# Weight loads in parts, a later clearing of the row table, and weight pieces spread over other stages

## The diff under test

The weights of sa, ffn, xa1 and la are loaded as 4, 4, 3 and 3 column parts. From sequence 4 of xa0 on, one part (or the whole of `four` or `ssm`) follows each sequence's own loads; the rest goes between the pieces of sa. The clearing of `x_rows` and the first two piece loads move behind xa0. The 96 pieces are divided anew: sa 36 -> 24, ffn 6 -> 0, xa1 34 as before, ssm 0 -> 5, la 20 -> 18, ahead of the scatter 0 -> 2, behind it 0 -> 4, between the row additions of the expert blocks 0 -> 9.

```diff
--- before.py
+++ after.py
@@ -348,7 +348,8 @@
         loads = {"x": ["x"], "x_rest": ["x_rest"], "const": ["const"], "xa0_keys": ["xa0_keys"], "xa0": ["xa0"], "sa": ["sa"], "ffn": ["ffn"], "ssm": ["four", "ssm"],
                  "late": ["xa1", "la", "moe"]}
         load_sems = {name: sem(f"loaded_{name}") for name in loads}
-        loaded = {a: (load_sems[name], 16 * len(of)) for name, of in loads.items() for a in of}
+        parts_of = {"sa": 4, "ffn": 4, "xa1": 3, "la": 3}
+        loaded = {a: (load_sems[name], 16 * sum(parts_of.get(b, 1) for b in of)) for name, of in loads.items() for a in of}
         ctx_loaded = [sem(f"ctx_loaded{s}") for s in range(2)]
         gpt_loaded = [sem(f"gpt_loaded{s}") for s in range(2)]
         w_split = sem("w_split")
@@ -394,11 +395,14 @@
         PREV = {"xa0": "ln", "sa": "xa0", "ffn": "sa", "xa1": "ffn", "ssm": "xa1", "rope": "ssm", "la": "rope"}
         ORDER = ["ln", "xa0", "sa", "ffn", "xa1", "ssm", "rope", "la", "moe"]
         RUN = ORDER
-        SA_PIECES = 3 * INNER_STEPS
-        XA1_PIECES = SA_PIECES + 6
+        XA1_PIECES = 2 * INNER_STEPS
         XA1_STEPS = SEQS + 1
-        LA_PIECES = XA1_PIECES + 2 * XA1_STEPS
-        LA_EXTRA = EXPERTS * PIECES - LA_PIECES - INNER_STEPS
+        SSM_PIECES = XA1_PIECES + 2 * XA1_STEPS
+        SSM_STEPS = (1, 3, 7, 8, 9)
+        LA_PIECES = SSM_PIECES + len(SSM_STEPS)
+        LA_EXTRA = 6
+        ROUTE_PIECES = LA_PIECES + INNER_STEPS + LA_EXTRA
+        BLOCK_PIECES = ROUTE_PIECES + 2
         w_parts, x_rows = t["w_parts"], t["x_rows"]
 
 
@@ -418,6 +422,12 @@
                     sp.sem_inc(counter, CREDIT)
             sp.sem_inc(credited, 1)
 
+            def load_part(name, j):
+
+                n = W[name]["whole"].shape[1]
+                cut = [n * i // parts_of.get(name, 1) for i in range(parts_of.get(name, 1) + 1)]
+                sp.dma_start(W[name]["whole"][:, cut[j]:cut[j + 1]], t[name][:, cut[j]:cut[j + 1]]).then_inc(loaded[name][0], 16)
+
             def load_context(st, b):
 
                 hold(sp, G[st]["c_split"], b - 1)
@@ -452,6 +462,9 @@
                         sp.wait_ge(piece_split, c - 1)
                     sp.dma_start(piece_in[:, (c % 2) * PIECE:(c % 2 + 1) * PIECE], t["w"][c, :, :])\
                       .then_inc(piece_loaded[c % 2], 16)
+
+            early_parts = [("sa", j) for j in range(4)] + [("ffn", j) for j in range(4)] + [("four", 0), ("ssm", 0), ("xa1", 0), ("xa1", 1)]
+            late_parts = [("xa1", 2)] + [("la", j) for j in range(3)] + [("moe", 0)]
 
             if "xa0" in RUN:
                 for b in range(2):
@@ -466,18 +479,8 @@
                     if b + 3 < SEQS:
                         load_context("xa0", b + 3)
                     load_gp_turned(b)
-                    if 5 <= b < 9:
-                        name = ("sa", "ffn", "four", "ssm")[b - 5]
-                        sp.dma_start(W[name]["whole"], t[name]).then_inc(loaded[name][0], 16)
-                    if b == 10:
-                        sp.wait_ge(zeroed, 1)
-                        sp.dma_start(x_rows.rearrange("(b p) n -> p b n", p=BLOCK),
-                                     zeros.unsqueeze(1).broadcast_to([BLOCK, BLOCKS, ROW])).then_inc(cleared, 16)
-                    if b == 12:
-                        load_piece(0)
-                        load_piece(1)
-            for name in ("xa1", "la", "moe"):
-                sp.dma_start(W[name]["whole"], t[name]).then_inc(loaded[name][0], 16)
+                    if b >= 4:
+                        load_part(*early_parts[b - 4])
 
             def pass_piece(c):
 
@@ -489,8 +492,15 @@
             hold(sp, G["xa0"]["c_split"], SEQS)
             for b in range(2):
                 load_context("xa1", b)
+            load_piece(0)
+            load_piece(1)
             for c in range(XA1_PIECES):
                 pass_piece(c)
+                if c % 4 == 0 and c // 4 < len(late_parts):
+                    load_part(*late_parts[c // 4])
+            sp.wait_ge(zeroed, 1)
+            sp.dma_start(x_rows.rearrange("(b p) n -> p b n", p=BLOCK),
+                         zeros.unsqueeze(1).broadcast_to([BLOCK, BLOCKS, ROW])).then_inc(cleared, 16)
             for k in range(XA1_STEPS):
                 if k == 0:
                     load_context("xa1", 2)
@@ -515,15 +525,19 @@
             sp.sem_inc(sp_passed, 1)
             load_expert(0)
             load_expert(1)
+            for c in range(SSM_PIECES, LA_PIECES):
+                pass_piece(c)
             announce_expert(0)
             announce_expert(1)
-            for c in range(LA_PIECES, EXPERTS * PIECES):
+            for c in range(LA_PIECES, ROUTE_PIECES):
                 pass_piece(c)
 
             hold(sp, G["la"]["summed_up"], TILES)
             sp.dma_start(t["out"][0:TOKENS, :].rearrange("(i p) n -> p i n", p=P),
                          x[:, :].rearrange("p (i n) -> p i n", n=D)).then_inc(x_stored, 16)
             sp.dma_start(t["out"][TOKENS:TOKENS + P, :], x[:, 0:D]).then_inc(x_stored, 16)
+            for c in range(ROUTE_PIECES, BLOCK_PIECES):
+                pass_piece(c)
             hold(sp, G["la"]["xt"], TILES)
             sp.wait_ge(cleared, 16)
             load_expert(2)
@@ -531,6 +545,8 @@
             sp.wait_ge(scattered, 16 * 2 * TILES)
             for b in (FAST, 0, 1, FAST + 1, 2, FAST + 2, FAST + 3):
                 sp.dma_start(block_in[:, b, :], x_rows[b * BLOCK:(b + 1) * BLOCK, :]).then_inc(rows_in[b], 16)
+            for c in range(BLOCK_PIECES, EXPERTS * PIECES):
+                pass_piece(c)
             for s in range(2):
                 sp.wait_ge(piece_stored[s], 16 * EXPERTS * PIECES // 2)
             sp.wait_ge(routed, 2)
@@ -1631,7 +1647,7 @@
                         own = row_part(i).bitcast(F16)[:, 0:2 * D]
                         pool.tensor_tensor(own[:, D:], xn[:, :], own[:, 0:D], ALU.subtract).then_inc(g["row_lo"].sem, 1)
                     if st == "sa":
-                        pieces = range(3 * k, 3 * k + 3)
+                        pieces = range(2 * k, 2 * k + 2)
                     else:
                         first = LA_PIECES + k + min(k, LA_EXTRA)
                         pieces = range(first, first + 1 + (k < LA_EXTRA))
@@ -1682,15 +1698,10 @@
                 pool.sem_inc(tables, 1)
                 chain.restart()
 
-                for c in range(SA_PIECES, SA_PIECES + 2):
-                    split_piece(c % 2, c // 2)
                 for i in range(TILES):
                     hold(pool, G["ffn"]["rstd"], i)
                     inverse_root(G["ffn"], i, 1, mv_pair[:, 2 * (i % 4) + 1:2 * (i % 4) + 2], "stats", "rstd",
                                  rstd_pair[:, i % 4:i % 4 + 1])
-                    if i < 4:
-                        c = SA_PIECES + 2 + i
-                        split_piece(c % 2, c // 2)
                     if i in (4, 6):
                         cross("xa1", opening=(i - 4) // 2)
                     chain.restart()
@@ -1740,10 +1751,15 @@
                                      rstd_pair[:, i % 4:i % 4 + 1], omega)
                     if live(k, 3, TILES):
                         join_turns(k - 3)
+                    if k in SSM_STEPS:
+                        c = SSM_PIECES + SSM_STEPS.index(k)
+                        split_piece(c % 2, c // 2)
                     chain.restart()
             if "la" in RUN:
                 inner("la")
 
+            for c in range(ROUTE_PIECES, BLOCK_PIECES):
+                split_piece(c % 2, c // 2)
             hold(pool, G["la"]["row_lo"], TILES)
             pool.wait_ge(cleared, 16)
             pool.wait_ge(routed, 3)
@@ -1751,6 +1767,8 @@
                 for rank in range(2):
                     pool.indirect_dma_start(x_rows[:, :], bass.IndirectOffsetOnAxis(ap=slots[:, 2 * i + rank:2 * i + rank + 1], axis=0),
                                             row_part(i), None).then_inc(scattered, 16)
+            for c in range(BLOCK_PIECES, BLOCK_PIECES + 4):
+                split_piece(c % 2, c // 2)
             pool.wait_ge(x_stored, 32)
             for b in range(BLOCKS):
                 pool.wait_ge(out_taken, b + 1)
@@ -1758,6 +1776,8 @@
                     pool.wait_ge(added, 16 * b)
                 pool.indirect_dma_start(t["out"][:, :], bass.IndirectOffsetOnAxis(ap=row_of[:, b % 4:b % 4 + 1], axis=0),
                                         block_out[:, b % 2, :], None, compute_op=ALU.add).then_inc(added, 16)
+                for c in range(BLOCK_PIECES + 4 + 4 * b, min(BLOCK_PIECES + 8 + 4 * b, EXPERTS * PIECES)):
+                    split_piece(c % 2, c // 2)
 
 
         @block.vector
```

## The computation

```python
x = x + _L0_xattn_ref(_layernorm(x), ctx, ctx, group_prob, mask, ...)   # cross attention: softmax(qk + mask) * group_prob
x = x + _L0_attn_ref(_layernorm(x), ...)                                # self attention, 16 heads
x = x + _L0_ffn_ref(_layernorm(x), ...)                                 # eight experts, all computed for every token
x = x + _L1_xattn_ref(_layernorm(x), ctx, ...)                          # second cross attention
x = x + _L1_attn_ref(_layernorm(x), ...)                                # state-space layer
x = x + _L1_ffn_ref(_layernorm(x), ...)                                 # attention, then the experts:
def moe(x, router_w, router_b, W1, b1, W2, b2, W3, b3):
    topv, topi = jax.lax.top_k(x @ router_w + router_b, 2)
    h = (x @ W2[e] + b2[e]) * silu(x @ W1[e] + b1[e])                   # per expert e
    return weighted sum over the two chosen experts of (h @ W3[e] + b3[e])
```

## Baseline

| what | before |
|---|---|
| median of 3 runs | 916.59 us (915.09 to 918.97) |
| profiled execution: time, span | 913.25 us, 911.3 us |
| TensorE busy | 794.5 us (87%) |
| VectorE busy | 532.9 us (58%) |
| ScalarE busy | 428.8 us (47%) |
| GpSimd busy | 467.2 us (51%) |
| mean granted TensorE clock | 0.978 |
| gp load (64 KB), median from issue to landing | 3.0 us |
| x_rows clearing (2,990 KB), the same | 11.4 us |
| sa weights (1,797 KB) and ffn weights (2,068 KB), the same | 8.7 and 9.4 us |

### Profiler output for the unedited kernel

How to read it: one execution, slowest core, us unless ns; L and a number is a source line. 1 busy time by engine, 2 the same in 40 slices (tenths; PEclk the granted TensorE clock), 3 DMA queues, 4 the chain that set the end, 5 groups by cost and what they waited for, 6 DMA issues and landing times.

```text
span 911.3 us, 22535 instructions
## 1 busy us (share of the span) xinstructions
PE 794.5 (87%) x7777; PEld 586.4 (64%) x7777; DVE 532.9 (58%) x1449; ACT 428.8 (47%) x1495; POOL 467.2 (51%) x673
## 2 busy tenths in 40 slices
PE   5898978799988988899998868787689999999996
PEld 4676756688866435677776657676565665665664
DVE  4676858568763444678887576699453342332332
ACT  2777757345552432566667112587412333333322
POOL 6675645365656874987774268556744112111112
PEclk9999989999998999999999999999889999999999
DMA  6137452364555132665545520424373375156112
GB/s 216 54 120 227 137 154 61 146 180 124 165 152 173 47 92 70 183 183 157 163 109 154 195 83 1 140 70 119 94 249 109 82 246 173 25 164 173 19 13 24
DMA packets 65613, 115.00 MB, mean 126 GB/s; under 512 B 6368, under 2 KB 22496, under 8 KB 64992
## 3 DMA queue, kind: packets, MB, share of 16 engines
q1 hardware_dynamic: 59120, 106.29, 37.6%
q0 software_dynamic: 4080, 5.15, 3.4%
q10 hardware_dynamic: 2304, 2.13, 0.9%
HBM read 78.99 MB, written 34.55 MB: 125 GB/s over the span
## 4 chain that ended last, share of the span: by engine, by line
PE 59%; DVE 16%; ACT 10%; issue 6%; POOL 4%; DMA 3%; SPq 1%; POOLq 0%; DVEq 0%; another core or an unknown queue 0%; ACTq 0%
ACT probs L1333 6%; PE ps L997 6%; PE ps L678 5%; PE ps L1158 5%; PE ps L1160 4%; PE ps L1159 4%; PE ps L694 3%; DVE probs L1861 2%; PE ps L556 2%; PE ps L1182 2%; PE ps L718 2%; PE ps L1170 2%; PE ps L1184 2%; PE ps L1183 2%; PE ps L576 2%
## 5 line engine op out<-in xcount | busy, mean ns | idle before, releaser
L1759 POOL DMA_INDIRECT out_x<-vbuf,kbuf x23 | 35.9, 1560 | 176.0 <-ACT vbuf L1450 170.1
L1526 POOL TENSOR_TENSOR piece_out<-piece_in,piece_out 128x512 f16<-128x512 f32 x96 | 114.7, 1195 | 7.7
L2334 DVE TENSOR_TENSOR probs<-ps,ctx_t 128x512 f32<-128x512 f32 x46 | 29.6, 686 | 127.2 <-PE ps L1160 127.2
L678 PE MATMUL ps<-pack_const,probs 128*128 128x128 f32 x512 | 75.2, 279 | 5.4 <-issue 3.1
L1525 POOL CAST piece_out<-piece_in 128x512 f16<-128x512 f32 x96 | 61.2, 637 | 34.5 <-DMA w_parts<-piece_out 33.9
L678 PEld LDWEIGHTS ps<-pack_const,probs 128*128 128x128 f32 x512 | 57.6, 142 | 22.1 <-issue 15.8
L1158 PE MATMUL ps<-arena,qbuf 128*128 x184 | 70.0, 380 | 1.3 <-ACT qbuf L1443 1.3
L556 PE MATMUL ps<-ones 128*128 128x256 f16 x455 | 61.0, 292 | 10.2 <-DMA pack_const<-in_const 9.6
L1159 PE MATMUL ps<-arena,qbuf 128*128 x184 | 69.7, 379 | 0.0
L1160 PE MATMUL ps<-arena,qbuf 128*128 x184 | 69.7, 379 | 0.0
L1274 ACT ACTIVATE probs<-probs,mx 128x256 f32<-128x256 f32 x128 | 63.1, 498 | 7.3 <-DVE mx L1861 7.3
(11 more groups left out here) (321 smaller groups left out, 2168.8 us busy)
## 6 DMA issues: line engine op xcount, KB each, us to landing
piece_in<-in_w SPq DMA_DIRECT2D x96, 256.0 KB, 3.0
w_parts<-piece_out SPq DMA_DIRECT2D x96, 256.0 KB, 3.3
arena<-w_parts SPq DMA_DIRECT2D x8, 3072.0 KB, 12.7
ctx_t<-in_ctx SPq DMA_DIRECT2D x32, 256.0 KB, 3.0
x_rows<-arena SPq DMA_DIRECT2D x1, 2990.0 KB, 11.4
qbuf<-x_rows ACTq DMA_DIRECT2D x16, 130.0 KB, 2.5
arena<-in_ffn SPq DMA_DIRECT2D x1, 2068.0 KB, 9.4
mask_i<-in_mask SPq DMA_DIRECT2D x32, 64.0 KB, 2.8
```

Source lines behind the costliest of these rows:

```text
L678: last = pe.transpose(AB[:, o:o + P], pr[:, 2 * c + n, kt * P:(kt + 1) * P], ident)
L1526: pool.tensor_tensor(both[:, PIECE:], src, both[:, 0:PIECE], ALU.subtract).then_inc(piece_split, 1)
```

## On the chip

Run time went up by 0.53%.

| what | before | after |
|---|---|---|
| median of 20 runs each | 915.06 us (908.87 to 918.97) | 920.74 us (914.96 to 924.44) |
| ratio to before, 95% interval | | 1.0053 (1.0037 to 1.0069) |
| span of the profiled execution | 911.3 us | 919.7 us |
| TensorE busy, mean granted clock | 794.5 us, 0.978 | 796.9 us, 0.971 |
| GpSimd busy | 467.2 us | 462.6 us |

A forecast was written before the change was run, and what follows sets the result against it. Three places of the chain of waits, each set by something other than TensorE's own work, were taken to matter; -14 - 4 - 0.5 + 5.8 + 1 = -11.7 us gave 905 us, between 897 and 914 us.

The forecast's parts named there:

- The last 13 pieces beside the expert blocks: Expert blocks: GpSimd mostly idle, fourth expert's load delayed perhaps 10 us within slack; 1 us together with two pieces ahead of scatter.
- strongest way to the other side: Last pieces hold back fourth expert's weights and additions, blocks wait 10 to 15 us, first-stage contention; about 920 us, slower 0.05.
- The first cross attention: Loads in parts and later clearing make two held-up small loads ordinary ones with slack: -4, -9 and -1 us.
- the slower clock: First cross attention, behind the second gap: 1 us taken off.
- The second stall: First cross attention, behind the row table's clearing: issue and landing took 12.6 us; 9 us taken off.
- the first stall: First cross attention, load of gp behind a 1,797 KB weight load: 6.97 us against median 3.0; 4 us taken off.
- The end of self attention: Last variance waits for GpSimd, held by pieces and a store; two pieces a step instead of three give about 4 us.
- The feed-forward stage: Six pieces leaving it run beside TensorE's own work: gain 0 to 1 us, -0.5 in the sum.
- The state-space stage: Three of five new pieces fall into steps where GpSimd is the chain, 555 to 571 us: +5.8 us, charged in full.
- The two pieces ahead of the scatter: Fit into 11.5 us in which GpSimd is idle there; 1 us together with the last 13 pieces.

## Afterwards

### Why the prediction was wrong

The main cause: the last 13 weight pieces, now split beside the expert blocks, stand in SyncE's program ahead of the load of the fourth expert's weights, and hold it back by 18 us measured from the first expert matmul (from 45.9 us behind it to 64.1). TensorE then waits 12.9 us in one piece and runs the first matmuls behind the wait at half clock. With that load issued ahead of the last five pieces, and all the pieces still split beside the blocks, the kernel took 907.24 us instead of 920.74, and the blocks 236.1 us instead of 249.7. Here is the idle time and the clock behind it, in the timeline of TensorE after (start us, us, what; the first matmul that needs the fourth expert's weights):

```profile
748.52 0.60 PE L1174 MATMUL ps<-arena,qbuf 128*128 x1 [12.88 <-SPq L559]
748.92 0.63 PE L1175 MATMUL ps<-arena,qbuf 128*128 x1
749.34 0.63 PE L1176 MATMUL ps<-arena,qbuf 128*128 x1
...
753.41 0.38 PE L1174 MATMUL ps<-arena,qbuf 128*128 x1
```

In the kernel before, the first matmuls that need these weights:

```profile
742.20 0.39 PE L1158 MATMUL ps<-arena,qbuf 128*128 x1
742.42 0.38 PE L1159 MATMUL ps<-arena,qbuf 128*128 x1
```

Before, they follow each other at 0.22 us; after the wait at 0.42 us, the lower of the two levels (1.2 instead of 2.4 GHz), for 5 us, which costs another 2.3 us. Between 736 and 760 us the granted clock is 0.72, where before it was 1.00. The Trainium skill, "TensorE: Matmul & The Clock Gate", Part 1, describes such a cold stretch with issue gaps almost twice as long as later ones; the trace agrees, 0.42 against 0.22 us.

Point by point, with the step as it was forecast:

- **The last 13 pieces beside the expert blocks, forecast at +1 us; measured +15.0 us in the blocks. This is the step that failed.** The forecast saw the mechanism, a later load of the fourth expert's weights, but put the delay at 10 us and the slack above that, neither from a row. The slack can be read from the trace before. The load was issued at 722.52 us and landed 12.7 us later; the first matmul that needs it started at 742.2 us: a slack of 7 us. The delay is in the trace after: 13 pieces go through two buffers, and GpSimd waits for the buffer's store, 3.4 to 4.5 us beside the other traffic; from the first store (693.87 us) to the last (731.09 us) that takes 37 us, where GpSimd's own work is 13 x 1.87 = 24 us. A delay of 18.2 us, with a landing 1.5 us slower, less 7 us of slack is 12.7 us, about the wait of 12.9. The forecast named this very order as its strongest way to the other side, at 920 us, with a chance of 0.05 for a slower kernel. That the time came out at 920.74 is in part luck: that case also had new contention in the first stage and row additions that hold the blocks back, and the traces show neither.
- **The first cross attention, forecast at -14 us (4, 9 and 1); measured -9.3 us.** The 4 and 9 us were for two stalls, small loads of one sequence's mask and weight table held up behind a 1,797 KB weight load and behind the clearing of the row table, and 1 us for the slower clock. The mechanism was right. With the clearing put back into this stage and the weights still in parts the kernel was 8.0 us slower and the wait for the small load behind the clearing returned, while the one behind the weight load stayed away. The size was off by a third. The second stall was charged as the whole way of issue and landing, 12.6 us, less an ordinary one; but what a stall costs is the delay of what waits for it, and the sequence ahead of it had to end anyway. By the steps of the two traces the first stall cost 1.9 us and the second 7.2 us.
- **The end of self attention, forecast at -4 us; measured -3.0 us.** The pieces and the store left the chain, as forecast. Three more runs have two pieces a step and take 101.3, 102.5 and 101.4 us in this stage, where the traced run of the changed kernel takes 104.5; the two traces with three pieces a step have 107.5 and 107.8. So the gain is 3 to 6 us, and part of that spread is the granted clock, 0.95 in the slowest of the four and 1.00 in the two fastest.
- **The feed-forward stage, forecast at 0 to -1 us; measured -2.7 us.** The six pieces that left it make 0.4 us: with them put back the stage takes 75.5 us, without them 75.1, and 77.8 before. The rest is mostly one place of the trace before, where a VectorE operation took 1.55 instead of 0.69 us and the matmul group behind it 3.09 instead of 1.73 us. Why is open.
- **The state-space stage, forecast at +5.8 us; measured +5.9 us in its own length.** Three pieces fell into steps in which GpSimd is the chain. In three traces with the five pieces the stage takes 62.6 to 62.7 us, in three without them 56.8. With all five moved into the next attention, the time was only 2.6 us lower, within what the runs leave open: a term of a stage isn't yet a term of the sum.
- **The last attention and the routing, not charged; +1.3 and +1.1 us.** The attention stage takes 89.6 to 92.3 us in the six traces, in no order with its 18 to 23 pieces, so its 1.3 us says nothing. The two pieces ahead of the scatter did fit into idle time, as forecast: GpSimd still waits 7.1 us for VectorE there.

The other stages sum to about -7 us in the traces, and the blocks turned them into a loss. With all pieces in their old places the loads in parts and the later clearing gave 905.91 us, 10 us below before. With all pieces in the new places and only the order of the fourth expert's load put right it was 907.24 us: the new places, meant as a gain, show none.

### What to carry to other kernels

Work that fills an idle engine can still be expensive through the queue that serves it: look at what the issuing engine's program holds behind it, and compute the delay from the number of round trips and the slack of the next item from its landing and its first use. A wait for "all pieces stored" ahead of a load that needs only the early ones is such a place; here it was worth 14 us to move one load ahead of the last five pieces. Large transfers that nobody waits for are best put where no small transfer has a deadline; here that was worth 8.0 us.

### What the runs showed of the hardware that was not expected

- Behind the clearing of 2,990 KB the issue of a small load itself took long: 4.62 us on SyncE before, and 6.75 us with the clearing put back beside the loads in parts, where most other issues of such loads in this stage took 0.5 to 0.6 us and the longest 1.5 us. Behind the weight load of 2,068 KB the next two issues took 0.47 and 1.47 us. So the clearing held up the issuing engine too, not only the landing; why it does so more than a weight load no run shows. The Trainium skill, "DMA: Bandwidth & Descriptors", section "Issuing engines are not separate DMA queues", says that the transfers of all issuers run on the same 16 engines and that the time to start one is usually small beside the transfer; the trace agrees for most loads, and not behind this clearing.
- A DMA share of 0.71 instead of 0.50, with 31 instead of 11 us of GpSimd work in the same 70 us, left TensorE in the expert blocks at 69.1 of 70 us busy, and the blocks took 236.1 instead of 234.7 us in all. The traffic beside the blocks cost little; the order did.
- The same program up to the end of self attention ran that stage at a granted clock of 0.95 in one execution and 1.00 in another, with 95.6 and 91.4 us of TensorE busy time, and took 104.5 and 101.3 us. A difference of 3 us in one stage between two single traces can be the clock alone.
